# A shift that waits for one rounding alone, and exponentials that run 44 tiles behind the maxima in place of 46

## The diff under test

```diff
-        LAG = TILES + 14
+        LAG = TILES + 12
...
                 def shift(h):
 
                     entry = S2["shift", h]
-                    pe.wait_ge(mb_ready, h + 1)
+                    pe.wait_ge(rounded, h + 1)
                     if entry >= RINGS:
                         pe.wait_ge(s2_free, entry - RINGS + 1)
```

## The computation

```python
low = einsum(Qh, Kh) * SCALE                     # block means
row_max = low.max(-1)
norm = low - row_max + band * 5000.0
hi_mask = norm >= (256th largest of norm)        # 32x32 blocks that are kept
hi = Q @ K.T * SCALE                             # kept blocks only
max_vals = hi.max(-1)                            # for each query
attn = exp(hi - max_vals)
hi_out, hi_norm = attn @ V, attn.sum(-1)
low_attn = exp(low - row_max - 10000 * hi_mask) * 32
out = (hi_out * hi_corr + low_out * low_corr) / (hi_norm * hi_corr + low_norm * low_corr + 1e-6)
x = layernorm(x + out)
```

## The kernel as it stood

| | before |
|---|---|
| time, median of 3 runs | 599.23 us |
| span of the profiled execution, slowest core | 600.7 us |
| spans of the 8 cores | 592.9 to 600.7 us |
| PE, DVE, ACT, POOL busy | 92%, 81%, 63%, 36% |
| 160 to 200 us: PE, DVE, ACT busy | 39.84, 38.81, 36.88 us |
| 94 to 98 us (maxima alone): PE, DVE, ACT busy, granted clock | 3.52, 4.00, 0.00 us, 0.50 |
| 436 to 440 us (exponentials alone): PE, DVE, ACT busy | 3.98, 0.00, 3.87 us |
| transfers qa<-em, 16 KB each, from issue to landing | 1.8 us |
| last multiply by V starts, evacuation of the last head starts | 438.88 us, 440.68 us |

### Its profile

One profiled execution on the slowest core, in us unless ns is written; L12 is line 12 of the kernel. 1 busy time (PEld: TensorE's weight loads), 2 busy tenths in 40 slices (PEclk: granted clock), 3 DMA queues, 4 the chain that ended last, 5 costly groups with the idle time before them and its releaser, 6 DMA issues. The chain is left out here.

```text
span 600.7 us, 12240 instructions; the slowest of 8 cores (592.9 to 600.7 us)
## 1 busy us (share of the span) xinstructions
PE 550.3 (92%) x4579; PEld 216.3 (36%) x4579; DVE 486.1 (81%) x839; ACT 380.7 (63%) x740; POOL 216.2 (36%) x288
## 2 busy tenths in 40 slices
PE   4867758899999999999999999999969999999994
PEld 1413431122323232322233223323325466555562
DVE  2688879989999999999999999994346866795565
ACT  1633110189999999999999999998764265242232
POOL 9242430210542455235523553245301232232230
PEclk9898995589999999999999999999989899998999
DMA  8422920046457744764487547841010000001001
GB/s 231 135 95 83 130 48 31 10 58 95 88 92 125 105 88 84 126 113 86 87 135 134 80 94 117 125 89 39 8 47 0 2 1 1 0 2 36 0 2 35
DMA packets 35313, 42.88 MB, mean 71 GB/s; under 512 B 8307, under 2 KB 25845, under 8 KB 35254
## 3 DMA queue, kind: packets, MB, share of 16 engines
q1 hardware_dynamic: 34614, 41.46, 37.8%
q10 hardware_dynamic: 640, 0.64, 0.4%
HBM read 33.02 MB, written 6.56 MB: 66 GB/s over the span
## 5 line engine op out<-in xcount | busy, mean ns | idle before, releaser
L954 DVE TENSOR_REDUCE mx<-s 128x1 f32<-128x1024 f32 x256 | 296.8, 1217 | 9.9 <-PE s L1089 8.3
L931 ACT ACTIVATE pt<-s 128x512 f32<-128x512 f32 x512 | 272.7, 600 | 26.9 <-PE s L1105 24.2
L1089 PE MATMUL s<-ka,qa 64*128 64x512 f16 x512 | 169.3, 407 | 5.8 <-DVE mx L954 2.9
L1129 PE MATMUL acc<-pt,v 128*32 128x256 f32 x2048 | 164.3, 393 | 0.9
L1105 PE MATMUL s<-qa,ka 64*128 64x512 f16 x512 | 160.7, 386 | 0.7 <-issue 0.3
L1129 PEld LDWEIGHTS acc<-pt,v 128*32 128x32 f32 x2048 | 40.9, 108 | 100.3 <-ACT pt L931 65.0
L1775 PE MATMUL gu<-x_hi,gu_w 128*128 128x512 f16 x232 | 76.2, 390 | 0.0
L1352 POOL TENSOR_TENSOR h_lo<-hh,h_hi 128x512 f16<-128x512 f32 x31 | 35.9, 1159 | 103.1 <-ACT h_hi L1404 103.1
L1105 PEld LDWEIGHTS s<-qa,ka 64*128 64x128 f16 x512 | 35.5, 93 | 103.4 <-ACT pt L931 79.0
L1443 ACT ACTIVATE sg<-gu 128x512 f32<-128x512 f32 x31 | 18.5, 596 | 76.8 <-PE gu L1775 73.3
L842 POOL TENSOR_TENSOR mb<-mfull,down 128x8 f16<-128x8 f32 x16 | 3.5, 222 | 158.3 <-DVE mfull L958 158.3
(11 more groups left out here) (282 smaller groups left out, 603.7 us busy)
## 6 DMA issues: line engine op xcount, KB each, us to landing
qa<-s_q SPq DMA_DIRECT2D x96, 128.0 KB, 4.3
ka<-s_k SPq DMA_DIRECT2D x96, 64.0 KB, 4.5
qa<-em SPq DMA_DIRECT2D x134, 16.0 KB, 1.8
s_k<-parts SPq DMA_DIRECT2D x8, 256.0 KB, 2.1
s_wide<-em SPq DMA_DIRECT2D x15, 128.0 KB, 5.3
qa<-s_wide SPq DMA_DIRECT2D x30, 64.0 KB, 4.3
gu_w<-in_gate SPq DMA_DIRECT2D x15, 128.0 KB, 4.1
gu_w<-in_up SPq DMA_DIRECT2D x15, 128.0 KB, 3.8
```

Of the source, the lines that this page charges most:

```text
L931: nc.scalar.activation(pt[:, tile % PTS], s2[:, entry % RINGS], ACT.Exp, scale=1.0 / SCORE_UNIT).then_inc(s2_free, 1)
L954: nc.vector.reduce_max(mx[:, h % TINY, tq, half:half + 1], s1[:, entry % 2].rearrange("p a k -> p (a k)"), AX_X).then_inc(s1_free, 1)
L1089: mm = nc.tensor.matmul(s1[:, entry % 2, w % 2], qa[0:ROWS, h % 2, kc, tq * P:(tq + 1) * P], ka[0:ROWS, h % 2, kc * CHUNK:(kc + 1) * CHUNK ...
L1129: last = nc.tensor.matmul(acc[i * VW:(i + 1) * VW, h % 2], v[:, h, k], probs, start=(k == 0), stop=(k == KT - 1))
```

## Forecast, written ahead of the run

It took VectorE to pace before the first exponential, then TensorE with ScalarE just behind. About 0.4 us (landing-limited) plus 0.2 us (earlier wait) gave 599.23 - 0.6 = 598.6 us, range 597.3 to 600.4 us.

## On the chip

New time over old: 1.0025, so close to no change.

| | before | after |
|---|---|---|
| time, median | 599.32 us (16 runs) | 600.58 us (16 runs) |
| ratio, after to before, 95% interval | | 1.0025 (1.0013 to 1.0037) |
| last maximum of the first head to the last evacuation, mean of 6 cores | 330.69 us | 332.00 us |

The kernel became slower by 0.25%, about 1.5 us.

What follows compares the result with a forecast made beforehand.

Steps and rivals of the forecast that it cites:

- the margin: Later heads, second shift transfer's landing to the score needing it: 0.06 us, where it was 1.1 us; expected mostly to hold.
- the earlier wait: First head's shift, TensorE's wait before it: about 0.2 us gained; nothing in the later heads.
- one pair: Start of the exponentials: the smaller lag lets the first start earlier by one pair of maxima, 1.18 us at most.
- the landing: First head: the first score must wait for the second shift transfer, near 116.3 us, leaving a gain of about 0.4 us.
- the 0.6 us forecast: Gain at the front, first head: about 0.6 us, to 1.2 us if TensorE's clock also rises earlier.
- The strongest case for a slower kernel: Fifteen later heads: landing 0.2 us late each, TensorE stands, 3 us lost, 601.6 us; slower by over 0.2%: chance 0.20.

## Review

### Why the prediction was wrong

**The main cause.** (Heads are counted from 0; a unit is two steps.) The kernel was slower because, with two steps less, the head's first score waits for a 16 KB transfer that now and then lands late. Before the change the score had its place 11 steps behind the shift; now it has it 9 steps behind, and the margin behind an ordinary landing (1.8 us from issue) fell from about 1.1 us to nothing. Where a 16 KB instruction transfer of TensorE meets the shift, the second shift transfer took 3.3 us instead (head 9, core 0), and TensorE, which paces this stage, stood for the difference: head 9 took 21.09 us in place of 19.76 us, head 12 20.78 us in place of 20.13 us, as means of six cores. With the lag kept at 44 and the shift placed one unit earlier, which restores the margin, both took 19.76 us and the kernel ran at 0.9989 (0.9979 to 0.9999) of the time before. In these two heads that kernel also has the instruction transfer at another place, where it meets the fourth shift transfer; what the margin does is seen apart from this with 11 steps of distance: in heads 1 to 14 of the traces before the change and with the earlier shift, second transfers that took up to 2.96 us left the head's first score where it was, and from 3.1 us on it came later. With the lag alone, and the earlier wait left out, it ran at 1.0034.

**What was right.** That where nothing lands late two tiles take the same time at either lag (1.11 us), and that a smaller lag brings about one pair: the forecast put it at 1.18 us at most, and behind the last shift 1.26 us were gained. That the landing holds the first head's first score: TensorE stood 0.87 us ahead of it. The size was less good: the forecast was 0.6 us, 0.4 us by the landing and 0.2 us by the earlier wait, and the score moved by 0.40 us in all, of which the earlier wait gave 0.09 us. That the earlier wait is worth nothing in the later heads: alone, it made 599.56 us of 599.76 us, ratio 0.9995 (0.9984 to 1.0006). The kernel with the smaller lag and the earlier shift took 0.58 us less than the one before it (599.13 against 599.71 us). That this is close to the 0.6 us forecast is in part luck, since its first score also came 0.17 us nearer to the maximum than after the change, and a late landing in head 12, which the kernel before had, is missing there.

**The step that failed.** The prediction took the margin as 0.06 us and expected it "mostly to hold, with little lost over fifteen heads". It was worked out with 1.8 us for the landing, the median of 134 transfers. In the ordinary heads this was nearly right: they lost 0.031 us each, 0.38 us in twelve. But some landings are much later, and a margin of zero pays for them in full: heads 9 and 12 lost 1.98 us together, where the forecast had little for all fifteen. The sum for a late landing is simple and holds on core 0: in head 12 before the change the second transfer took 3.3 us, 1.5 us more than usual, less the margin of 1.1 us, and the interval was 0.37 us longer than 19.76; in head 9 after the change it took 3.3 us as well, with no margin, and the interval was 1.48 us longer; in head 12 after the change it took 2.6 us, and the interval was 0.79 us longer. The trace before held what was needed to see the danger: its head 12 already took 20.13 us with a landing of 3.3 us at the second transfer, its head 15 had one of 3.2 us there, and its head 9 had one of 3.2 us at the fourth. The second transfer of head 12, and the first score behind it, in the trace before:

```profile
L772 SPq DMA_DIRECT2D qa<-em x1: 591/591/591, 352.7 to 352.7; - x1
...
DMA to landing us min/median/max: 3.3/3.3/3.3
...
356.01 0.09 PEld L1105 LDWEIGHTS s<-qa,ka 64*128 64x128 f16 x1 [0.76 <-issue]
```

The strongest case for a slower kernel had the right mechanism, a landing behind the score, with the wrong shape: 0.2 us in every head, where it was 0.03 us in twelve and over a microsecond in one.

**Why those heads.** Each head met the instruction transfer at another place. It belongs to TensorE: 160 more waits in TensorE's program moved the long interval from head 9 to head 10 (19.77 and 21.58 us, on core 0) and the instruction transfer of head 12 to head 13 (21.13 us), while 32 more waits in SyncE's program left head 9 as it was (21.06 us, mean of six cores). By the smaller lag TensorE has done one more pair of scores when a shift comes, and in head 9 the instruction transfer came about 0.9 us nearer to the shift transfers than before, 1.6 us behind the first in place of 2.5 us (1.2 to 1.6 us on all eight cores, 2.3 to 2.6 us before); so it met the second transfer and no longer the fourth. The change thus took the margin away and moved the disturbance onto it. That the lag moved it by exactly this count of instructions is argued, not shown. The Trainium skill, in "Runtime: NRT & Kernel Launch", section "Instruction fetch mechanics", says that each sequencer refills its instructions in 16 KiB blocks over a DMA queue of its own, and that crossing a block is mostly hidden. The trace agrees on the size for q8 (36 transfers, 0.59 MB, 16.4 KB each) and on a queue that follows TensorE's program; the instruction transfers of q14 are of 8 KB (23 transfers, 0.19 MB). The refill was hidden for TensorE itself as far as seen: in head 9 it had ended by 295.8 us (1.04 us from 294.69 us), and TensorE stood until the shift transfer landed near 296.9 us. It was not hidden for the transfers beside it, and through them it cost 1.48 us in that head on core 0.

**What stays open.** Why a single 16 KB transfer holds up a small one by 1.5 us, and SyncE's next issue by 0.6 us or more, isn't shown. Nor is the share of the other instruction queue, q14, in head 12. The 0.32 us between the shifts of heads 0 and 1, where the clock rises, may be scatter. About 2 us of the 6 us that the kernel with lag 46 and the shift one unit later lost were not found.

### What to carry to other kernels

Before a distance in a software pipeline is cut, hold the new margin against the slowest landings of that transfer, head by head, and not against the median: here 1.8 us was the median and 3.3 us was in the same trace. If the distance behind a load is to shrink, start the load earlier by as much in the same change; moving the shift up by one unit turned 1.0025 into 0.9989. The instruction transfers came at nearly the same place of the program on all cores (1.2 to 1.6 us behind the first shift transfer in head 9), and the reordering moved them. A stall that turns up in one or two repetitions of a loop alone, on all cores alike, is worth a look at the instruction queues.

### What the runs showed of the hardware that I had not expected

- One 16 KB instruction transfer delays the small data transfers in flight: the slowest of the eight landed after 2.2 to 3.6 us where 1.8 us is usual, and the slowest issue on SyncE's queue took 0.7 to 1.9 us in place of 0.59 us. It was so in all 381 heads, over the cores of all eight traces, in which q8 came between 0 and 4.3 us behind the first issue.
- With 160 more waits in TensorE's program, all long satisfied, the first maximum came 9.6 us later, 0.06 us for a wait.
- Setting the shift one unit later, nothing else, cost 1.03% (605.66 us against 599.71 us). Part of it goes by a way of its own: the loads behind the shift on SyncE's queue started later, one of them landed after 5.1 us, and TensorE stood 1.03 us for it on core 0.
